# Maxima first on GpSimd, the turn of the normalised input behind the third scores

**Trace summary.** How to read it: one execution, slowest core, us unless ns; L and a number is a source line. 1 busy time by engine, 2 the same in 40 slices (tenths; PEclk the granted TensorE clock), 3 DMA queues, 4 the chain that set the end, 5 groups by cost and what they waited for, 6 DMA issues and landing times.

```text
span 241.1 us, 8591 instructions
## 1 busy us (share of the span) xinstructions
PE 216.1 (90%) x2692; PEld 165.3 (69%) x2694; DVE 196.3 (81%) x604; ACT 175.5 (73%) x465; POOL 135.2 (56%) x333
## 2 busy tenths in 40 slices
PE   2984889989999999999999999998998869799973
PEld 1443567878787787887788788786875636378852
DVE  7895588878888788888888888889878567899992
ACT  2433268878888887888888888887877897589871
POOL 6534568766677777677777767785454324300000
PEclk9998599999999999999999999999999999999999
DMA  5957766786565565555655556555300000011214
GB/s 146 317 153 195 213 185 191 204 214 191 161 166 156 160 199 152 169 175 153 179 165 159 175 152 182 167 161 170 106 3 5 6 1 0 0 46 43 88 43 131
DMA packets 41915, 33.05 MB, mean 137 GB/s; under 512 B 28384, under 2 KB 36448, under 8 KB 41888
## 3 DMA queue, kind: packets, MB, share of 16 engines
q1 hardware_dynamic: 41456, 31.86, 45.8%
q10 hardware_dynamic: 432, 0.86, 1.3%
HBM read 23.92 MB, written 8.39 MB: 134 GB/s over the span
## 4 chain that ended last, share of the span: by engine, by line
PE 40%; POOL 17%; issue 16%; DVE 15%; DMA 4%; SPq 3%; ACT 2%; POOLq 1%; DVEq 0%; ACTq 0%
PE pS L819 6%; POOL rstd L356 6%; PE pO L849 6%; PE pT L832 5%; DVE nmax L618 3%; DMA ctx_sb<-ctxT 2%; POOL xh L407 2%; PE pA L917 2%; DMA qa<-nT 2%; PE pR L862 2%; PE pA L895 2%; PE pB L877 2%; SPq L315 2%; POOL nrest L377 2%; POOL npart L375 2%
## 5 line engine op out<-in xcount | busy, mean ns | idle before, releaser
L618 DVE TENSOR_REDUCE nmax<-pS 128x4 f32<-128x512 f32 x128 | 84.7, 684 | 22.1 <-PE pS L819 21.3
L437 ACT ACTIVATE probs<-pT 128x512 f32<-128x512 f32 x128 | 75.9, 598 | 4.0 <-PE pT L832 2.5
L356 POOL TENSOR_TENSOR rstd<-ve,mhalf 128x1 f32<-128x1 f32 (+1 forms) x43 | 28.2, 656 | 59.8 <-DVE ve L646 58.8
L819 PE MATMUL pS<-ka,qa 96*128 96x128 bf16 x512 | 50.1, 222 | 3.7 <-DMA ka<-part_dram 3.3
L832 PE MATMUL pT<-qa,ka 128*128 128x128 bf16 x512 | 49.3, 219 | 1.1 <-DMA qa<-nT 0.8
L849 PE MATMUL pO<-probs,va 128*18 128x128 f32 x1024 | 40.5, 276 | 0.0
L819 PEld LDWEIGHTS pS<-ka,qa 96*128 96x128 bf16 x512 | 35.8, 101 | 5.5 <-DMA ka<-part_dram 3.7
L832 PEld LDWEIGHTS pT<-qa,ka 128*128 128x128 bf16 x512 | 36.7, 98 | 3.1 <-DMA qa<-nT 1.2
L849 PEld LDWEIGHTS pO<-probs,va 128*18 128x18 f32 x1024 | 22.5, 97 | 7.2 <-issue 0.7
L400 POOL TENSOR_TENSOR parts<-rest,zeros 128x256 bf16<-128x256 f32 x29 | 21.0, 725 | 1.6 <-DVE rest L738 1.6
L758 DVE TENSOR_TENSOR hlo<-hT,hhi 128x512 fp32r<-128x512 f32 x32 | 21.2, 686 | 0.0
(11 more groups left out here) (120 smaller groups left out, 469.4 us busy)
## 6 DMA issues: line engine op xcount, KB each, us to landing
qa<-part_dram SPq DMA_DIRECT2D x32, 288.0 KB
ka<-part_dram SPq DMA_DIRECT2D x96, 96.0 KB
part_dram<-parts SPq DMA_DIRECT2D x32, 192.0 KB, 2.7
ctx_sb<-ctxT SPq DMA_DIRECT2D x16, 128.0 KB, 3.5
out<-res SPq DMA_DIRECT2D x7, 256.0 KB, 2.3
xs<-x SPq DMA_DIRECT2D x2, 384.0 KB, 6.3
w_ffn<-W_ffn ACTq DMA_DIRECT2D x1, 514.5 KB, 6.8
qa<-nT SPq DMA_DIRECT2D x32, 12.0 KB
```

Of the source, the lines that this page charges most:

```text
L356: pool.tensor_tensor(rstd[:, s, which], ve[:, 1 - s, which], mhalf[:, which], ALU.pow).then_inc(rstd_made, 1)
L437: act.activation(probs[:, n % 2, u], pT[u % 2][:, :], ACT.Exp, scale=float(DK) ** -0.5).then_inc(exped, 1)
L618: dve.tensor_reduce(nmax[:, m % 2, u * QUAD:(u + 1) * QUAD], pS[u % 2][:, :].rearrange("p (h s) -> p h s", h=QUAD), AX.X, ALU.max, negate= ...
L819: mm = pe.matmul(pS[u % 2][:, j * P:(j + 1) * P], qa[0:MROW, n % RING, h], ka[0:MROW, n % RING, h], start=True, stop=True)
```

**Timings so far.**

| what | us |
|---|---|
| median of 3 runs (lowest, highest) | 243.24 (243.02, 243.79) |
| the profiled execution: its own time, its span | 243.04, 241.1 |
| busy: PE, DVE, ACT, POOL | 216.1, 196.3, 175.5, 135.2 |
| 0 to 55 us of the span: PE, DVE, ACT, POOL busy | 43.65, 42.33, 29.00, 33.46 |
| 55 to 160 us (the steady stretch) | 103.83, 89.03, 87.69, 78.57 |
| 160 to 185 us (last periods of the attention) | 23.33, 21.80, 19.13, 13.87 |
| 185 to 241.1 us (mostly feed-forward) | 45.33, 43.10, 39.67, 9.25 |

**Task.**

```python
def attention(q, k, v, W_q, W_k, W_v, W_o, b_o):      # per entry: 128 rows, 16 heads, DK = 8
    qh, kh, vh = (einsum('bsd,hdk->hbsk', a, W) for a, W in ((q, W_q), (k, W_k), (v, W_v)))
    attn = softmax(einsum('hbsk,hbtk->hbst', qh, kh) / sqrt(DK), axis=-1)
    out = einsum('hbst,hbtk->hbsk', attn, vh)         # heads side by side again
    return out @ W_o.T + b_o

def ffn(x, W1, b1, W2, b2):                           # 128 -> 512 -> 128
    h = gelu(x @ ternary(W1).T + b1)
    return h @ ternary(W2).T + b2

x = x + tanh(g_xattn) * attention(layernorm(x), ctx, ctx, ...)
x = x + tanh(g_ffn) * ffn(layernorm(x), ...)
```

**Modification.** In GpSimd's period the four operations on the maxima go ahead of rstd and shift. On ScalarE the fourth exponential goes ahead of the normalised input; the copy of the turned input goes behind the rounding of x2hi, and the copy of the turned product ahead of the second exponential and of oT. On VectorE the split of x2 goes between the reciprocal and the product, and the statistics of x2 behind the product. On TensorE the turn of the input goes behind the third scores and the turn of the second normalised input, and now waits for the copy of the maxima; the turn of the product goes ahead of the second half of the product with v. The turn of the maxima always waits for v and for the rest in the shared bank.

```diff
--- before.py
+++ after.py
@@ -347,6 +347,20 @@
             def period(T, n):
 
 
+                m = n + 1
+                if live(T, m):
+                    s = m % 2
+                    after(pool, reduced, T, m, UNITS)
+                    after(pool, max_turned, T, m - 2)
+                    pool.tensor_tensor(npart[:, s, 0], nmax[:, s], zeros[:, 0:H], ALU.add).then_inc(nsplit, 1)
+                    after(pool, nsplit, T, m, 4, 1)
+                    pool.tensor_tensor(nrest[:, s, 0], nmax[:, s], npart[:, s, 0], ALU.subtract).then_inc(nsplit, 1)
+                    after(pool, nsplit, T, m, 4, 2)
+                    pool.tensor_tensor(npart[:, s, 1], nrest[:, s, 0], zeros[:, 0:H], ALU.add).then_inc(nsplit, 1)
+                    after(pool, nsplit, T, m, 4, 3)
+                    pool.tensor_tensor(npart[:, s, 2], nrest[:, s, 0], npart[:, s, 1], ALU.subtract
+                                       ).then_inc(nsplit, 1)
+
                 m, k, s = n + LEAD, n - 4, n % 2
                 which = slice(0 if live(T, k) else 1, 2 if live(T, m) else 1)
                 if live(T, m) or live(T, k):
@@ -367,20 +381,6 @@
                         pool.memset(qa[64:P, m].rearrange("p h s -> p (h s)").bitcast(F32), 0.0).then_inc(pool_pad, 1)
                         pool.wait_ge(pool_pad, m + 1)
 
-                m = n + 1
-                if live(T, m):
-                    s = m % 2
-                    after(pool, reduced, T, m, UNITS)
-                    after(pool, max_turned, T, m - 2)
-                    pool.tensor_tensor(npart[:, s, 0], nmax[:, s], zeros[:, 0:H], ALU.add).then_inc(nsplit, 1)
-                    after(pool, nsplit, T, m, 4, 1)
-                    pool.tensor_tensor(nrest[:, s, 0], nmax[:, s], npart[:, s, 0], ALU.subtract).then_inc(nsplit, 1)
-                    after(pool, nsplit, T, m, 4, 2)
-                    pool.tensor_tensor(npart[:, s, 1], nrest[:, s, 0], zeros[:, 0:H], ALU.add).then_inc(nsplit, 1)
-                    after(pool, nsplit, T, m, 4, 3)
-                    pool.tensor_tensor(npart[:, s, 2], nrest[:, s, 0], npart[:, s, 1], ALU.subtract
-                                       ).then_inc(nsplit, 1)
-
                 m = n + 3
                 if live(T, m):
                     if isinstance(T, int) and m == 0:
@@ -470,20 +470,11 @@
 
             def period(T, n):
                 exp(T, n - 1, 2)
+                exp(T, n - 1, 3)
                 first_norm(T, n + LEAD)
-                exp(T, n - 1, 3)
 
                 if isinstance(T, int) and n == B:
                     gelu(0, [0])
-
-                m = n + LEAD
-                if live(T, m):
-
-                    if live(T, n + 1):
-                        after(act, max_turned, T, n + 1)
-                    else:
-                        after(act, xh_turned, T, m)
-                    act.copy(xhT[:, m % 2], proj_bank(T, m)[:, 0:P]).then_inc(xh_copied, 1)
 
                 m = n + 1
                 if live(T, m):
@@ -510,6 +501,11 @@
                 if live(T, m):
                     after(act, xh2_turned, T, m)
                     act.copy(x2hi[:, bass.ds(entry(T, m) * P, P)], pB[:, 0:P]).then_inc(xh2_rounded, 1)
+
+                m = n + LEAD
+                if live(T, m):
+                    after(act, xh_turned, T, m)
+                    act.copy(xhT[:, m % 2], proj_bank(T, m)[:, 0:P]).then_inc(xh_copied, 1)
                 exp(T, n, 0)
 
                 m = n + LEAD
@@ -530,6 +526,10 @@
                              proj_bank(T, n + LEAD)[:, 2 * P:3 * P].rearrange("p (j r k) -> p j r k", j=PAIRS, r=2)
                              ).then_inc(v_copied, 1)
 
+                m = n - 2
+                if live(T, m):
+                    after(act, on_turned, T, m)
+                    act.copy(onT[:, m % 2], pB[:, 0:P]).then_inc(on_copied, 1)
                 exp(T, n, 1)
 
                 m = n - 1
@@ -537,11 +537,6 @@
                     after(act, pv_done, T, m, 2)
                     after(act, o_turned, T, m - 2)
                     act.copy(oT[:, m % 2], pO[:, 0:2 * P]).then_inc(o_copied, 1)
-
-                m = n - 2
-                if live(T, m):
-                    after(act, on_turned, T, m)
-                    act.copy(onT[:, m % 2], pB[:, 0:P]).then_inc(on_copied, 1)
 
             def stored_before(eng, T, m):
 
@@ -687,9 +682,7 @@
                     dve.reciprocal(rden[:, m % 2].rearrange("p (q r) -> p q r", q=PAIRS), turned[:, :, 2 * DK:VW]
                                    ).then_inc(rden_made, 1)
 
-                if live(T, k):
-                    after(dve, x2_made, T, k)
-                    dve.bn_stats(st2[:, k % 2], x2[:, k % 2]).then_inc(bn2_done, 1)
+                split_x2(T, n - 5)
                 if live(T, m):
                     after(dve, rden_made, T, m)
 
@@ -697,8 +690,9 @@
                                       turned[:, :, 0:2 * DK].rearrange("p q (r k) -> p q r k", r=2),
                                       rden[:, m % 2].rearrange("p (q r) -> p q r", q=PAIRS).unsqueeze(3)
                                       .to_broadcast([P, PAIRS, 2, DK]), ALU.mult).then_inc(on_made, 1)
-                split_x2(T, n - 5)
                 if live(T, k):
+                    after(dve, x2_made, T, k)
+                    dve.bn_stats(st2[:, k % 2], x2[:, k % 2]).then_inc(bn2_done, 1)
                     after(dve, bn2_done, T, k)
                 if live(T, n + LEAD + 1):
                     after(dve, bn1_done, T, n + LEAD + 1)
@@ -889,9 +883,8 @@
                 if not live(T, n):
                     return
                 after(pe, nsplit, T, n, 4)
-                if not live(T, n + LEAD - 1):
-                    after(pe, v_copied, T, n - 2 + LEAD - VLAG)
-                    after(pe, rest_made, T, n - 2 + LEAD)
+                after(pe, v_copied, T, n - 2 + LEAD - VLAG)
+                after(pe, rest_made, T, n - 2 + LEAD)
                 pe.transpose(pAb[:, 0:P], npart[:, n % 2].rearrange("p i h -> p (i h)"), identb[:, :]
                              ).then_inc(max_turned, 1)
 
@@ -902,6 +895,7 @@
                 last = n - 2 if isinstance(T, int) and n <= FILL else n - 1
                 after(pe, rest_made, T, last)
                 after(pe, v_copied, T, last - VLAG)
+                after(pe, max_copied, T, n - LEAD + 1)
                 pe.transpose(proj_bank(T, n)[:, 0:P], xh[:, n % 2], ident[:, :]).then_inc(xh_turned, 1)
 
             def project(T, n):
@@ -987,10 +981,10 @@
                 turn_o(T, n - 2)
                 if isinstance(T, int):
                     keep_warm(WARM_TURN.get(n, 0))
-                turn_xh(T, n + LEAD)
                 turn_max(T, n + 1)
                 scores(T, n + 2, 2)
                 turn_xh2(T, n - 5)
+                turn_xh(T, n + LEAD)
                 keyed_scores(T, n, 0)
                 scores(T, n + 2, 3)
                 if isinstance(T, int):
@@ -1008,8 +1002,8 @@
                     up(0, [2])
                     turn_on(T, n - 2)
                 else:
+                    turn_on(T, n - 2)
                     probs_v(T, n - 1, 1)
-                    turn_on(T, n - 2)
                 if isinstance(T, int) and n == -3:
 
                     pe.wait_ge(wsum_made, 2)
```

**Estimate beforehand.** It took TensorE as almost saturated in a steady period of about 5.17 us, idling before the turn of the maxima. Gains of 1.4 us (periods) and 0.4 us (last periods) gave 243.2 - 1.8 = 241.4 us, range 237.5 to 245.5.

**Effect.** Slower: a run takes 1.5% more time than it did.

The changed kernel took 246.92 us (median of 4 runs, 246.58 to 248.54); the kernel before, beside it, 243.51 us. The ratio is 1.0148 with a 95% interval of 1.0104 to 1.0193: slower by about 3.6 us, or 1.5%. The profiled execution took 246.59 us, its span is 244.6 us (before 241.1).

A forecast was written before the change was run, and what follows sets the result against it.

The forecast's parts named there:

- The turn of the maxima comes 0.37 us earlier: TensorE, steady periods: the turn directly follows the turn of the output, at 104.45 instead of 104.82, winning 0.37 us.
- The longer chain from the turn of the maxima to project costs 0.32 us, so 0.05 us a period is won: Steady periods: the chain takes 1.2 us, 0.32 more; TensorE has scores to fill it, net gain 0.05 us a period.
- 27 periods: Whole kernel: the net gain of 0.05 us a period was counted over some 27 periods, giving 1.4 us.
- The last periods keep the earlier maxima, 0.4 us: Last periods, with no input turned any more: they keep the earlier maxima without paying, an estimated gain of 0.4 us.
- Split and product exchange neighbours, priced at nothing: VectorE's list: moving split and product, with the product's turn before the second probabilities, only exchanges neighbours; no cost or gain.
- The strongest way to the other side: ScalarE: xhT 0.2 us late stalls project each period, 247.3 us at worst, nearer 246 if partly; slower overall had chance 0.28.

**Why the prediction was wrong.**

The forecast was 241.4 us, a little faster than before; the measured time is 246.92 us, 1.5% slower. The main cause is in two parts of about equal size. First, the turn of the normalised input had to wait for the copy of the turned maxima, which shares its bank: with the maxima turned into another bank the changed kernel took 1.0038 of the time before instead of 1.0148, some 2.7 us less. Second, VectorE's product and statistics were put behind the split of x2, which waits for ScalarE: with that order alone put back it took 1.0031, some 2.9 us less. With both undone it took 0.9899, so these two make up the whole net loss, and what is left of the change gains about 1%.

- **"The turn of the maxima comes 0.37 us earlier": right.** It followed the turn of the output by 0.27 us instead of 0.64, and its wait for GpSimd is gone. That this wait was all the idle time of TensorE was not right: beside its 4.6 us, the same view of the kernel before has 4.2 and 4.0 us ahead of the weight loads for the turns of the product and of the output, some 0.2 us a period each, for which it names no other engine:

```profile
PEld pB L870 <- issue: 4.2, 20, 0.2
PEld pR L862 <- issue: 4.0, 19, 0.2
```

- **"The longer chain from the turn of the maxima to project costs 0.32 us, so 0.05 us a period is won": the mechanism was right, the size was not.** The chain measured 1.36 us in the steady stretch (median of 18 periods), not 1.2, against 0.88 before; that costs 0.48 us, more than the 0.37 us won. The forecast's own terms add up to 1.23 us. The rest is mainly one hand-over: priced at 0.05 us like the others, the one from the end of nT's copy to the turn of the input took 0.14 us (median). In some periods nT's copy began up to 0.13 us late as well, behind the normalised input on ScalarE. With this half of the change alone (the maxima first and the late turn of the input) the period became 0.14 us longer. In the changed kernel it became only 0.035 us longer, since the early turn of the product, priced at nothing, gave some 0.1 us back: without it the period was 5.35 us instead of 5.24.
- **The filling periods were priced like steady ones.** The sum has 27 periods; only 18 lie between the marks of the steady stretch. Up to entry 7 the profiled execution lost 0.80 us, with the turn of the input waiting up to 0.43 us for nT. Much of the 0.80 us may be the clock of that execution, whose mean over the first 60 us was 0.91, before 0.94: with only VectorE's order put back, at a mean of 0.94, the kernel came to entry 7 only 0.22 us later than the kernel before.
- **"The last periods keep the earlier maxima, 0.4 us": outweighed.** From the last steady entry to the tenth GELU the changed kernel took 2.0 us longer. With the product side (the order on VectorE and the early turn of the product) as before, that stretch became 0.77 us shorter, which agrees with the step; the other half of the change took more than that away.
- **"Split and product exchange neighbours, priced at nothing": this is the step that failed most.** They are neighbours only in the list. In the change to the feed-forward layer the split waited 1.83 us for x2hi, and whatever is listed ahead of it runs during that wait for nothing. The change put product and statistics behind it, so that 0.73 us instead of 0.21 us lay between the split and the next work, for two entries in turn, and TensorE stood 0.86 us for the product. In the steady stretch the same order made 0.30 us more from the third maximum to the fourth. There it was hidden, as the lines read, because GpSimd's rstd and shift had left the loop: put alone into the kernel before, the product side of the change took 253.16 us, a ratio of 1.0359.
- **The strongest way to the other side**, a late xhT that stalls project in every period, 246 to 247.3 us, named what happened in the first part of the loss. The agreement with 246.92 us is partly chance: the steady periods lost less than it says, and the second part came from elsewhere.

Part of the 2.0 us in the profiled run may be TensorE's clock, which fell to 1.2 GHz for some 3.5 us shortly after a pause of 1.77 us. VectorE's order costs without that too: of the two kernels with the maxima in the other bank, in which the clock did not fall there, the one with the changed order took 52.72 us for that stretch and the one with the old order 51.64 us. Against the changed kernel as it is, the old order saved 1.60 us, so an estimate of the clock's part is the difference, some 0.5 us.

On the shared bank: the wait for nT is there although the input goes into other columns of the bank than the maxima. The Trainium skill, "PSUM — Partial Sum Buffer", section "PSUM bank collisions raise a hardware error", says to guard PSUM with semaphores by bank and quadrant, not by address. No run here shows what would happen without the guard; the run with another bank shows what it cost.

**What to carry to other kernels.**

An operation that may wait for another engine should stand behind all ready work of its own list. "Exchanging neighbours" is free only where neither waits and nothing listed behind waits for either; that has to be looked up in each stage, filling and last periods included. When a stage is moved ahead of another in a shared PSUM bank, the copy between them becomes a link of the chain; here a free piece of another bank removed it, for 0.09 us a period. Parts of a change are not independent: here one part was harmless in the steady periods only beside another, which had taken 0.93 us (GpSimd's rstd and shift) out of the same loop.

**What the runs showed of the hardware.**

TensorE's clock fell to its lower level within 1.6 us after the end of a pause of 1.77 us in the changed kernel, and of pauses of 1.76 us in the runs with the product side alone and with the turn of the product put back. It did not fall after 1.76 us with the maxima turned into pO, nor after 1.37 us with VectorE's order put back. In the run with the product side alone it also fell at 193.9 us, where TensorE had not stood longer than 0.90 us at a time in the 10 us before. So a pause of about 1.77 us was followed by the lower level in some runs and not in others, and the clock also fell once without such a pause.
